# Graph-attention node degrees: summed by ScalarE in the adjacency cast, or by matmuls on TensorE

## The edit

The cast of a graph's adjacency is issued as four activations, one for each block of 128 rows, and each writes the sum of its rows to a column of `deg`. The sixteen degree matmuls, their semaphore, their column of ones and the copy out of PSUM are gone, and VectorE compares `deg` with zero once the cast is done.

```diff
     logit_pe = sem("g_logit_pe")
     kdiag_ready = sem("kdiag_ready")
     kmax_pe = sem("kmax_pe")
-    deg_pe = sem("deg_pe")
     kd_ready = sem("kd_ready")
     kexp_ready = sem("kexp_ready")
     small_used = sem("small_used")
...
     bank_k = psum[3]
     bank_o = [banks.whole[:, 4 + 2 * i:6 + 2 * i, 0:2 * (D + 1)].rearrange("p i (t c) -> p i t c", t=2) for i in range(2)]
     k_tok = bank_s[:, 0:T * H].rearrange("p (t h) -> p t h", t=T)
-    deg_ps = bank_s[:, 64:64 + T]
     kmax_ps = bank_s[:, 128:128 + H]
     mean_ps = bank_s[:, 256:256 + D]
 
...
             nc.gpsimd.memset(neg_one[:], -1.0)
             nc.gpsimd.memset(half[:], 0.5)
             nc.gpsimd.memset(ones[:], 1.0).then_inc(const_ready, 1)
-            nc.gpsimd.memset(ones_h[:], 1.0).then_inc(const_ready, 1)
             chain.link(nc.gpsimd.memset(ident[:], 0.0))
             chain.link(nc.gpsimd.affine_select(out=ident[:], in_=ident[:], compare_op=ALU.not_equal, fill=1.0,
                                                base=0, pattern=[[-1, P]], channel_multiplier=1))
...
                 act.wait_ge(in_ready, (b + 1) * 32)
                 if later(b):
                     act.wait_ge(adjT_pe, b * 2)
-                nc.scalar.activation(adj_bf[:], adj_in, ACT.Copy).then_inc(adj_cast, 1)
+                for it in range(T):
+                    m = nc.scalar.activation(adj_bf[:, it, :], adj_in[:, it, :], ACT.Copy,
+                                             accum_out=deg[:, bass.ds(b * T + it, 1)])
+                m.then_inc(adj_cast, 1)
 
             def normalise(b):
                 act.wait_ge(rstd_ready, b + 1)
...
                 nc.tensor.matmul(kmax_ps, ones[0:H, :], kmax_diag[:], start=True, stop=True)
                 nc.tensor.matmul(mean_ps, xsum[:, 0:1].broadcast_to([P, P]), mean_w[:], start=True, stop=True).then_inc(kmax_pe, 1)
 
-            def degrees(b):
-                pe.wait_ge(adjT_ready, b * 2 + 2)
-                pe.wait_ge(kd_ready, b + 1)
-                for it in range(T):
-                    for jt in range(T):
-                        m = nc.tensor.matmul(deg_ps[:, it:it + 1], adjT[:, b, jt, it * P:(it + 1) * P],
-                                             ones_h[:], start=(jt == 0), stop=(jt == T - 1))
-                m.then_inc(deg_pe, 1)
-
             def values(b, jt):
                 for i in range(2):
                     if jt > 0:
...
                                              value[:, b % 2, jt, h, :], start=(jt == 0), stop=(jt == T - 1))
                 m.then_inc(head_pe, 1)
 
-            pe.wait_ge(const_ready, 3)
+            pe.wait_ge(const_ready, 2)
             turn_adj(0)
             pe.wait_ge(w_in, 8 * 16)
             for h in range(H):
...
             logits(0)
             pe.wait_ge(w_done, 3)
             spread_max(0)
-            degrees(0)
             pe.wait_ge(value_w_ready, 2)
             for jt in range(T):
                 values(0, jt)
...
                     if h == 2 and more:
                         spread_max(b + 1)
                         turn_adj(b + 1)
-                    if h == 3 and more:
-                        degrees(b + 1)
 
             turn(0)
             with pe.Fori(1, B - 1) as b:
...
                 nc.vector.tensor_tensor(relu_b[q_rows], kmax[:], logit_b[:], ALU.add).then_inc(kd_ready, 1)
 
             def begin_sum(b):
-                dve.wait_ge(deg_pe, b + 1)
-                nc.vector.tensor_copy(deg[:, bass.ds(b * T, T)], deg_ps)
-                nc.vector.tensor_scalar(lone[:, b % 2, :], deg_ps, 0.0, None, ALU.is_equal)
+                dve.wait_ge(adj_cast, b + 1)
+                nc.vector.tensor_scalar(lone[:, b % 2, :], deg[:, bass.ds(b * T, T)], 0.0, None, ALU.is_equal)
                 if later(b - 1):
                     dve.wait_ge(tanh_ready, b - 1)
                 chain.link(nc.vector.tensor_tensor(acc[:, b % 2], xn, out_b[:].unsqueeze(1).broadcast_to([P, T, D]), ALU.add))
...
 
             statistics(0)
             dve.wait_ge(w_in, 8 * 16)
-            dve.wait_ge(const_ready, 3)
+            dve.wait_ge(const_ready, 2)
             nc.vector.tensor_tensor(qk_sum[:, 0:1], qk_w[:, 0:1], qk_w[:, 1:2], ALU.add)
             nc.vector.tensor_tensor(qk_sum[:, 1:2], qk_b[:, 0:1], qk_b[:, 1:2], ALU.add)
             nc.vector.tensor_copy(fc_b_rep, fc_b[:].unsqueeze(2).broadcast_to([P, H, P]))
```

More of the change, by code:

```diff
@@ L75, in build @@
         ones = sb("ones", [P, P])
-        ones_h = sb("ones_h", [P, 1], F16)
         neg_half = sb("neg_half", [P, 16])
@@ L94, in build @@
             with ExitStack() as stage:
-                gat_layer(nc, t, stage, x_all, adjT, deg, ident, ident_bf, ones, ones_h, neg_half, psum,
+                gat_layer(nc, t, stage, x_all, adjT, deg, ident, ident_bf, ones, neg_half, psum,
                           const_ready, q_spread, room)
@@ L104, in build, with gat_layer @@
             attention_layer(nc, t, stage, x_all, out, ident, ident_bf, ones, neg_half, psum, aw)
-def gat_layer(nc, t, stage, x_all, adjT, deg, ident, ident_bf, ones, ones_h, neg_half, banks, const_ready, q_spread, room):
+def gat_layer(nc, t, stage, x_all, adjT, deg, ident, ident_bf, ones, neg_half, banks, const_ready, q_spread, room):
     psum = banks.banks
```

## What the kernel has to compute

```python
# graph attention (8 heads)
logits = q + jnp.swapaxes(k, -1, -2)
masked = logits + (1.0 - adj_mat[:, None]) * NEG
masked = jax.nn.leaky_relu(masked, negative_slope=0.01)
attn = jax.nn.softmax(masked, axis=-1)
out = attn @ feat_proj
...
# graph convolution, on the same adjacency
adj_hat = adj + jnp.eye(N, dtype=adj.dtype)
d = jnp.sum(adj_hat, axis=-1) ** (-0.5)
adj_norm = d[..., :, None] * adj_hat * d[..., None, :]
```

## Where the time went without the edit

| what | value |
|---|---|
| median of 3 runs | 2466.11 us (2465.45 to 2467.96) |
| the profiled execution | 2459.68 us, span 2458.0 us |
| TensorE matmuls busy | 2126.1 us (86%) |
| VectorE busy | 1618.5 us (66%) |
| ScalarE busy | 1186.7 us (48%) |
| mean granted TensorE clock | 0.903 of full speed |
| graph-attention stage | from 0 to about 729 us of the span |

### Profiler output for the unedited kernel

The page is one execution under the profiler, slowest core; times in us unless marked ns, Lnnn a source line. Parts: engine busy times, 40 slices in busy tenths (PEclk is TensorE's granted clock), DMA queues, the critical chain, the costliest instruction groups (busy, mean ns, idle before and its releaser), DMA issues.

```text
span 2458.0 us, 45846 instructions
## 1 busy us (share of the span) xinstructions
PE 2126.1 (86%) x14067; PEld 1360.2 (55%) x14131; DVE 1618.5 (66%) x3979; ACT 1186.7 (48%) x2652; POOL 552.1 (22%) x543
## 2 busy tenths in 40 slices
PE   7999999999974289746589999999999999999983
PEld 5888888888874267523334444444444444444441
DVE  4877787777877300177467777777776777767752
ACT  4656665666632044344245554545554555544541
POOL 0000000000005620276101322322322322322323
PEclk9999999999995589877799999999999999999986
DMA  3222122221211142111111101111101111101100
GB/s 118 91 77 82 64 96 71 77 85 61 79 54 66 46 132 91 45 34 25 33 34 33 31 14 38 37 35 38 33 14 36 38 34 38 38 7 38 38 1 9
DMA packets 86128, 123.49 MB, mean 50 GB/s; under 512 B 22997, under 2 KB 47705, under 8 KB 85977
## 3 DMA queue, kind: packets, MB, share of 16 engines
q1 hardware_dynamic: 77656, 107.32, 15.2%
q0 software_dynamic: 5248, 13.64, 1.8%
q10 hardware_dynamic: 3072, 0.53, 0.1%
HBM read 70.32 MB, written 19.14 MB: 36 GB/s over the span
## 4 chain that ended last, share of the span: by engine, by line
PE 37%; issue 5%; DVE 5%; ACT 2%; POOL 2%; ACTq 1%; POOLq 0%; DVEq 0%
PE banks L1972 7%; PE banks L1976 6%; PE banks L1955 5%; PE banks L2012 4%; PE banks L1997 3%; DVE a_top L2130 3%; PE banks L2035 2%; PE banks L2040 2%; PE banks L1958 2%; ACTq L1901 1%; PE banks L2029 1%; PE banks L2014 1%; ACT a_prob L1867 1%; PE banks L2054 1%; PE banks L1994 1%
## 5 line engine op out<-in xcount | busy, mean ns | idle before, releaser
L1867 ACT ACTIVATE a_prob<-banks,exp_scale 128x512 f32<-128x512 f32 x640 | 429.6, 686 | 456.2 <-PE banks L1955 303.2
L2130 DVE TENSOR_REDUCE a_top<-banks 128x1 f32<-128x384 f32 (+3 forms) x704 | 416.3, 636 | 177.7 <-PE banks L2014 172.5
L469 PEld LDWEIGHTS banks<-value,weight 128*128 128x128 f32 x4096 | 478.8, 195 | 39.6 <-issue 39.4
L469 PE MATMUL banks<-value,weight 128*128 (+1 forms) x4096 | 484.9, 278 | 1.7 <-ACT value L336 1.3
L571 DVE SCALAR_TENSOR_TENSOR weight<-q_row,k_steep,adjT 128x512 f32<-128x512 f32 x512 | 350.2, 746 | 15.6 <-issue 10.8
L1955 PE MATMUL banks<-q,k 98*128 98x512 f16 x640 | 247.4, 388 | 28.0 <-ACT a_prob L1867 14.1
L2012 PE MATMUL banks<-k,q 96*128 96x512 f16 (+3 forms) x1024 | 255.9, 307 | 15.1 <-DMA k<-k_lo 5.1
L345 ACT ACTIVATE head_share<-banks,rden 128x128 f32<-128x128 f32 x512 | 146.3, 369 | 202.1 <-DVE rden L582 200.9
L1972 PE MATMUL banks<-a_prob,a_v 128*32 128x512 f32 x1280 | 189.1, 665 | 24.3 <-ACT a_prob L1867 22.4
L1976 PE MATMUL banks<-a_prob,ones 128*32 128x512 f32 x1280 | 179.7, 635 | 0.0
L1835 POOL TENSOR_TENSOR r<-s,neg_half 128x16 f32<-128x16 f32 x32 | 93.0, 2907 | 377.9 <-DVE s L2082 377.9
(11 more groups left out here) (308 smaller groups left out, 3454.6 us busy)
## 6 DMA issues: line engine op xcount, KB each, us to landing
q_row<-q_spread SPq DMA_DIRECT2D x128, 256.0 KB, 3.8
room<-in_adj_dram SPq DMA_DIRECT2D x16, 1024.0 KB, 5.6
q<-q_hi SPq DMA_DIRECT2D x128, 128.0 KB, 2.3
q<-q_lo SPq DMA_DIRECT2D x64, 128.0 KB, 2.3
expert_in<-zero SPq DMA_DIRECT2D x8, 640.0 KB, 6.3
rows<-expert_in SPq DMA_DIRECT2D x8, 640.0 KB, 4.0
expert_out<-y POOLq DMA_DIRECT2D x8, 640.0 KB, 3.2
x_all<-in_x_dram SPq DMA_DIRECT2D x16, 256.0 KB, 2.8
```

Source lines behind the costliest of these rows:

```text
L469: m = nc.tensor.matmul(bank_o[h % 2][:, it // 2, it % 2, :], weight[:, h % 2, jt, it * P:(it + 1) * P], value[:, b % 2, jt, h, :], start=( ...
L1867: nc.scalar.activation(prob[:, prob_slot(par, g), n, :], score_bank(g, n), ACT.Exp, scale=exp_scale[:, 0:1]).then_inc(prob_ready, 1)
L2130: nc.vector.tensor_reduce(top[:, sc, n, experts[0]:experts[-1] + 1], ps[:, 0:width].rearrange("p (e k) -> p e k", e=len(experts)), AX, ALU ...
```

## A guess before measuring

The prediction took TensorE to bound the graph-attention stage. It summed 33 us for the degree pass and 13 us for the clock to 46 us off, with ScalarE's added work hidden: 2420 us, range 2410 to 2437.

## On the chip

The edit saved 2.5% of the run time.

| | before | after |
|---|---|---|
| median of 4 runs | 2467.03 us (2465.45 to 2470.75) | 2407.84 us (2401.11 to 2410.98) |
| ratio | | 0.9754, 95% interval 0.973 to 0.9778 |
| the profiled execution | 2459.68 us, span 2458.0 us | 2408.73 us, span 2407.0 us |
| end of the graph-attention stage (first instruction of the next stage on GpSimd) | 729.1 us | 673.8 us |
| rest of the span | 1728.9 us | 1733.2 us |

The change takes 59 us off. In the two traces the graph-attention stage alone is 55.3 us shorter; the code behind it is the same in both.

The account below looks back on a forecast made before the run.

Parts of the forecast that it names:

- TensorE sets the pace, so the pass comes off the end: Graph-attention stage: TensorE's matmuls run almost without a gap while VectorE and ScalarE wait; removing sixteen degree matmuls shortens each turn.
- The added work on ScalarE: Adjacency cast, 1.93 us, becomes four with accumulator reads: at least 2.7, about 3.2 us more, hidden in 3.13 us before head 2's collection.
- The fall of the clock: Behind the degree pass in loop turns: granted clock 0.50, put down to thin one-column passes; 2433 us if it falls elsewhere.
- The term of the clock: Loop turns of the graph-attention stage: without the drop to 0.50, 1.0 us more saved in some 13 turns, 13 us.
- The term of the pass: Degree matmuls and the wait ahead of them in the loop: about 2.35 us less a turn, 14 times, 33 us.
- The 0.4 us forecast for the first pass: Degree pass outside the loop, which took 0.55 us: its removal was to save about 0.4 us.

## Afterwards

### Why the prediction was right in direction and too small

**The main cause of the gain.** Sixteen degree matmuls stood on TensorE, which set the pace of the graph-attention stage (39.76 us busy of the 40 from 300 us on), in each of 14 loop turns. They took 2.1 us a turn because each had an address worked out in the loop (0.55 us at fixed addresses), and in most turns the clock fell behind them. Without them a turn lasts 39.74 us instead of 43.67 us on average, 3.93 us less; 14 turns make 55 us, and the stage ended 55.3 us earlier (673.8 us against 729.1 us). Fixing the addresses alone, with all sixteen matmuls kept, brought 2.99 of the 3.93 us (a turn of 40.68 us). The median went from 2467.03 to 2407.84 us.

**What the 3.93 us are made of.**

| step | mean turn, us | difference, us |
|---|---|---|
| before, mean of 12 turns | 43.67 | |
| before, the three turns at full clock | 42.36 | 1.31 clock |
| same sixteen matmuls at fixed addresses | 40.68 | 1.68 work on addresses |
| no matmuls (the change) | 39.74 | 0.94 the matmuls, their wait, VectorE's copy |

So the matmuls proper, even with the wait and VectorE's small copy, which no run takes apart, are the smallest part. The largest is that each had an address to be worked out in the loop, work that began 0.10 us ahead of the first matmul (277.20 and 277.30 us), when ScalarE was done and TensorE had nothing else to run. With fixed addresses alone, everything else as before, the kernel took 2419.53 us against 2461.95 beside it; with the pass only moved behind the first value projection, where the work on its addresses began 1.3 us ahead of the first matmul, under the projection, it took 2425.3 us and the pass shrank from 2.10 to 0.91 us.

**The step that the prediction took rightly: TensorE sets the pace, so the pass comes off the end.** It does: between the starts of heads 3 and 4 TensorE's line lost 2.53 us, and the whole turn, against one at full clock, 2.62 us.

**The added work on ScalarE was said to be hidden: right, but not where it was said to be, and with nothing to spare.** Four casts with sums took 2.57 us where one took 1.93. The prediction had at least 2.7, and 3.2 with an estimate for extra starts that named no row. No run shows these starts apart from the reads: the four casts begin 0.61 to 0.62 us apart, against 0.48 us for a quarter of the one cast (1.93 / 4). It added the accumulator reads on top, and they overlap the end of their casts (a read starts at 408.15 us, its cast ends at 408.27). It found the room in ScalarE's 3.13 us of waiting ahead of head 2's collection. The room was 0.56 us of idle time ahead of head 1's, of which nothing is left after the change, so at 3.2 us head 1's collection would have come later (what that would cost a turn, no run shows); that it doesn't is in part luck. A kernel after the change with the single cast and no degrees had the same turn of 39.74 us and the same ratio to the kernel before, 0.9754.

**The fall of the clock was put down to the thin passes of one column: half right.** It goes with the pass, and the clock stays at 1.00 in all loop turns after the change. But sixteen matmuls of one column lasting 0.55 us left the clock at 1.00. In the loop it fell only behind passes of 2.1 us, in which TensorE issues a matmul of one column every 0.13 us (2.10 / 16). What in them brings it down isn't shown: a pass of 2.1 us without the wait ahead of it, and 2.1 us without matmuls, were not run. Nine of twelve such passes were followed by a fall and three were not, where the prediction took one stretch for all turns. The falls have an order: in the five turns after the spared one at 277.30 us the projection behind the pass took 3.67, 3.43, 3.12, 2.79 and 2.49 us, and then 1.98 us in the next turn without a fall. So the clock fell a little later behind the pass in each turn until one was spared; why it does so stays open. This half-right cause didn't put the number out, since the change removes the pass and the fall together.

**The step that failed: the sizes of both terms in the sum.** The mechanism held in the main, and the gain was forecast too small. The pass was put at 33 us and the clock at 13 us; over 14 turns they measured about 37 us (2.62 us a turn) and 18 us (1.31 us a turn).

**The term of the clock was too small: 1.0 us a turn, measured 1.31.** It was read as the difference between one turn at full clock, 42.77 us, and an average of 43.77. That single turn was not typical: in it TensorE idled 0.29 us for VectorE's attention weights ahead of head 1. From the start of the transposes of x to that of head 1 it took 0.89 us (129.24 to 130.13), against 0.57 us in another turn at full clock (261.78 to 262.35). The three full-clock turns average 42.36 us.

**The term of the pass was too small: 2.35 us a turn, measured 2.62 (42.36 less 39.74).** It was the row of the pass plus the idle time shown ahead of it. By starts, the stretch from head 3 to head 4 shrank by 2.53 us: 0.40 us ahead of the pass, where the row showed 0.24, since the modelled end of the matmul ahead reaches into it; 2.04 us for the pass; and 0.09 us by which the projection behind it got shorter. The last 0.09 us lie elsewhere in the turn.

**The sum.** 14 turns of 3.93 instead of the forecast 3.35 us are 8 us more, so 55 of the measured 59 us are accounted for and 2420 us becomes about 2412. The 0.4 us forecast for the first pass don't show: the twelve measured turns begin at 73.38 us after the change and at 72.86 before. The remaining 4 us are not explained by a run. They lie within the scatter of the code behind the stage, which no kernel here changes: it took 1728.9 us in the trace before, 1733.2 after, and 1726.5 to 1738.3 in the three others. The range ended at 2410 us, too near for terms that rested on one turn and on the rows of a few passes.

### What to carry to other kernels

A row of small matmuls in a loop may cost several times their own time (here 2.10 us against 0.55): read the turn lengths and the granted clock behind them, and compare a pass outside the loop with one inside it. Where addresses are computed in the loop, don't put a burst of short matmuls right behind a semaphore wait, with nothing on TensorE to cover the work on its addresses; try to issue long matmuls that are ready ahead of the burst (here the pass went from 2.10 to 0.91 us, and the clock stayed at 1.00). Look for the room of added work on an engine ahead of its next instruction, not at its longest wait (here 0.56 us and not 3.13). Take the length of a turn from starts over many turns, never from one turn or from modelled ends.

### What the hardware showed unexpectedly

- The same sixteen matmuls took 2.10, 0.91 and 0.55 us: addresses computed right behind a wait, computed under earlier matmuls, and fixed. In the first two a register operation of 46 ns ran for each matmul, one about every 0.13 us, and the first began 0.10 and 1.3 us ahead of the first matmul; with fixed addresses there was none.
- Passes of 0.91 and 0.55 us left the clock at 1.00, passes of 2.1 us were followed by 0.50 in nine of twelve turns, at 1.7 us a turn (44.10 less 42.36).
- An accumulator read on ScalarE costs 0.21 us per activation of 512 columns, but starts 0.52 us after its activation (407.63 to 408.15), inside that one's 0.64 us, so four casts with sums were only 0.64 us longer than the one cast without.
